# A perceiver block on one core: tokens normalised and transposed one body ahead, a feature product behind the scores, four exponentials for five

**Profile.** The page is one execution under the profiler, slowest core; times in us unless marked ns, Lnnn a source line. Parts: engine busy times, 40 slices in busy tenths (PEclk is TensorE's granted clock), DMA queues, the critical chain, the costliest instruction groups (busy, mean ns, idle before and its releaser), DMA issues. The chain is left out here.

```text
span 1480.4 us, 30102 instructions
## 1 busy us (share of the span) xinstructions
PE 1241.2 (84%) x10481; PEld 752.9 (51%) x10482; DVE 772.5 (52%) x1602; ACT 349.3 (24%) x799; POOL 762.1 (51%) x610
## 2 busy tenths in 40 slices
PE   1898988998989998988989687986649999999960
PEld 0333333343333343333457465764538888888850
DVE  4456456456456456456359666887573222233241
ACT  2321133321223321233145121222301111111110
POOL 1134443334443244443149466886696886833880
PEclk9899999999999999999989898997779999999985
DMA  8533555334555333555054598332104443414252
GB/s 291 215 111 146 186 191 190 130 112 149 184 191 191 126 124 139 184 192 185 36 201 142 182 349 286 109 114 91 58 14 142 146 145 142 143 61 143 85 158 98
DMA packets 98084, 225.27 MB, mean 152 GB/s; under 512 B 12616, under 2 KB 29128, under 8 KB 93936
## 3 DMA queue, kind: packets, MB, share of 16 engines
q1 hardware_dynamic: 88304, 191.03, 37.4%
q0 software_dynamic: 9200, 32.51, 6.3%
q10 hardware_dynamic: 528, 1.05, 0.2%
HBM read 179.21 MB, written 45.35 MB: 152 GB/s over the span
## 5 line engine op out<-in xcount | busy, mean ns | idle before, releaser
L338 POOL TENSOR_TENSOR wb<-w,hcb 128x2048 f32<-128x2048 f32 x30 | 107.5, 3603 | 231.4 <-DVE hcb L644 231.4
L388 PE MATMUL S<-ctxT,x 32*64 32x416 f32 (+1 forms) x4096 | 184.0, 508 | 13.3 <-DVE ctxT L594 13.3
L388 PEld LDWEIGHTS S<-ctxT,x 32*64 32x64 f32 x4096 | 107.9, 132 | 90.9 <-issue 42.3
L577 DVE STREAM_TRANSPOSE ctxT<-ctx_one 128x1024 f32<-128x1024 f32 x128 | 147.4, 1209 | 0.0
L414 PE MATMUL O<-ctx_one,probsT 128*64 128x512 f32 (+1 forms) x576 | 144.7, 639 | 0.0
L342 POOL TENSOR_TENSOR wb<-wb,x 128x2048 f32<-128x2048 f32 x30 | 135.3, 4530 | 0.0
L531 ACT ACTIVATE ctxT<-S,nmx 128x512 f32<-128x512 f32 (+2 forms) x80 | 41.0, 528 | 359.9 <-DVE nmx L607 359.9
L1878 POOL TENSOR_TENSOR w_high<-w_low,f_zero 128x2048 fp32r<-128x2048 f32 x21 | 96.7, 4606 | 35.8 <-DMA w_low<-_L_ffn_gate_up_proj_dram 24.5
L330 POOL TENSOR_TENSOR xb<-x_sb,bqv_b 128x512 f32<-128x512 f32 x16 | 20.4, 1274 | 170.3 <-DMA x<-xb 170.3
L601 DVE TENSOR_REDUCE mx<-S 128x1 f32<-128x832 f32 x16 | 16.4, 1025 | 173.6 <-PE S L388 173.6
L489 ACT ACTIVATE x<-S,w2R,w3R 128x128 f32<-128x128 f32 x256 | 91.5, 453 | 55.0 <-PE S L379 55.0
(11 more groups left out here) (289 smaller groups left out, 2648.1 us busy)
## 6 DMA issues: line engine op xcount, KB each, us to landing
ctx_one<-in_ctx_dram SPq DMA_DIRECT2D x128, 512.0 KB, 5.1
x<-in_ctx_dram SPq DMA_DIRECT2D x16, 1024.0 KB
ctx_two<-in_ctx_dram SPq DMA_DIRECT2D x16, 1024.0 KB, 9.6
w_low<-_L_ffn_gate_up_proj_dram POOLq DMA_DIRECT2D x10, 1024.0 KB, 8.3
f_xt<-routed_x SPq DMA_DIRECT2D x39, 256.0 KB, 2.7
routed_y<-f_yt SPq DMA_DIRECT2D x39, 256.0 KB, 2.1
w_low<-_L_ffn_gate_up_proj_dram SPq DMA_DIRECT2D x6, 1024.0 KB, 8.6
routed_y<-zero SPq DMA_DIRECT2D x23, 256.0 KB, 4.6
```

Source lines behind the costliest of these rows:

```text
L338: pool.tensor_tensor(wb[:, b], w3[:], hcb[:, :, b, None].to_broadcast([P, C, D]), ALU.mult).then_inc(wb_step, 1)
L388: last = pe.matmul(S[64 * b:64 * b + 64, a, 0:tiles * Q], qr[a * Q:(a + 1) * Q, k, 64 * b:64 * b + 64], ctxT[a * Q:(a + 1) * Q, 0:tiles, b ...
L577: return dve.transpose(ctxT[:, pos:pos + 2, b], src[:, i:i + 2, :].rearrange("p t (k r) -> p t k r", r=Q))
```

**Starting point.**

| | us |
|---|---|
| median of 3 runs | 1485.23 (1482.28 to 1487.17) |
| the profiled execution, its time | 1482.13 |
| its span | 1480.4 |
| TensorE (PE) busy | 1241.2 (84%) |
| VectorE (DVE) busy | 772.5 (52%) |
| ScalarE (ACT) busy | 349.3 (24%) |
| GpSimd (POOL) busy | 762.1 (51%) |
| scores, L388, 16 pairs | 184.0 |
| value products from `ctx_one`, L414, 16 pairs | 144.7 |
| products L395 with `hqT` / with `f3` | 60.4 / 59.0 |

**Computes.**

```python
def _L0_xattn_ref(encoder_hc, decoder_hq, w_sim, b_sim, W_qv, b_qv):
    d = encoder_hc.shape[-1]
    w1, w2, w3 = (w_sim[:d], w_sim[d:2 * d], w_sim[2 * d:])
    Sim = (encoder_hc @ w1)[:, :, None] + (decoder_hq @ w2)[:, None, :] + jnp.einsum('bid,bjd->bij', encoder_hc * w3, decoder_hq) + b_sim[0]
    A = jax.nn.softmax(Sim, axis=2)
    hq_hat = jnp.einsum('bij,bjd->bid', A, decoder_hq)
    Batt = jax.nn.softmax(jnp.max(Sim, axis=2), axis=1)
    hc_bar = jnp.einsum('bi,bid->bd', Batt, encoder_hc)[:, None, :]
    hc_hat = jnp.broadcast_to(hc_bar, encoder_hc.shape)
    feats = jnp.concatenate([encoder_hc, hq_hat, encoder_hc * hq_hat, encoder_hc * hc_hat], axis=-1)
    return feats @ W_qv + b_qv
...
x = x + _L0_xattn_ref(_layernorm(x, axis=-1), ctx_1024, ...)      # x: (32, 64, 512), ctx_1024: (32, 1601, 512)
x = x + _L0_attn_ref(_layernorm(x, axis=-1), ...)
x = x + _L0_ffn_ref(_layernorm(x, axis=-1), ...)
```

**Patch.**

- `norm` for the tokens of the pair after next runs ahead of the exponentials on ScalarE. TensorE transposes them at the body's end into the last bank of `S` (`turn_tokens`), and ScalarE copies them to `hcT` there (`tokens`); they no longer use a `T` bank, and the probs change banks.
- The four blocks of `spread_queries` go in two groups: two at tile 2 of the values, two behind the values.
- `brow` is multiplied in at tile 5 of the values, not at 10, and the exponential of `erow` goes ahead of the first queries on ScalarE.
- The product with `f3` goes behind the scores; the product with `wb` is cut in two, with the first two groups of transposed probs between the halves.
- VectorE transposes the fourth context part ahead of `f3`; the sum of the exponentials and three of the four early context transposes go ahead of `add_x` and of the drain of the third group of probs.
- The first two exponentials are one, so there are four.

```diff
-AT_AFTER = [1, 2, 5, 5]
-EXPS = 5
+AT_AFTER = [1, 1, 4, 4]
+EXPS = 4
...
-    if front:
-        bank[0].append("hc")
...
-        bank[q % 2].append(f"probs{q}")
+        bank[(q + 1) % 2].append(f"probs{q}")
...
+            def turn_tokens(f):
+
+                pe.wait_ge(hc_ready, f + 1)
+                pe.wait_ge(exp_done, EXPS * f)
+                for c in range(C):
+                    last = pe.transpose(S[:, QUADS - 1, c * P:(c + 1) * P], tok_rows[:, c * P:(c + 1) * P], ident[:])
+                last.then_inc(hcT_full, 1)
+
+            def spread_queries(f, fs, blocks):
+
+                pe.wait_ge(hcT_ready, f + 1)
+                for e in blocks:
...
+            def own_product(p, s, chunks):
+
+                for c in chunks:
+                    for b in range(2):
+                        last = pe.matmul(Y[64 * b:64 * b + 64, :], hcT[s][:, c, 64 * b:64 * b + 64], wb[:, b, c, :],
+                                         start=False, stop=(c == C - 1))
                 return last
...
                     if n == 2 and step != "last":
-                        spread_queries(p + 1, 1 - s, p, step)
+                        spread_queries(p + 1, 1 - s, (0, 1))
...
-                    if n == 10:
+                    if n == 5:
 
                         pe.wait_ge(x1_ready, p)
                         pe.wait_ge(brow_ready, p + 1)
...
                 front, back = step != "last", step != "first"
-                f = p + 1
-                if front:
-                    pe.wait_ge(hc_ready, f + 1)
-                    turn_tile(0, "hc", tok_rows, p, step)
+                f, fs = p + 1, (1 - s) if back else 0
+                half = C // 2
                 if back:
                     values(p, s, step)
-                else:
-                    pe.wait_ge(spread_ready, QUADS)
-                    spread_queries(f, 0, p, step)
-                if back:
+                    if front:
+                        spread_queries(f, fs, (2, 3))
                     pe.wait_ge(hqh_ready, p + 1)
                     turn_tile(0, "hqh", tok_rows, p, step)
                     if first(p):
                         pe.wait_ge(w12_in, 16)
                     pe.wait_ge(hcb_step, p + 1)
                     pe.wait_ge(hqT_ready, p + 1)
-                    product(hqT, 0, True, False)
-                    pe.wait_ge(t_free[0], turn(0, "hqh", p, step) + 1)
-                    product(f3, C, False, False)
+                    product(hqT, 0, range(C), True)
+                else:
+                    pe.wait_ge(spread_ready, QUADS)
+                    turn_tokens(f)
+                    spread_queries(f, fs, range(QUADS))
                 if front:
                     pe.wait_ge(turned, len(PARTS_ONE) * (f + 1))
                     pe.wait_ge(q_ready, DB * (f + 1))
                     scores().then_inc(qk_done, 1)
                 if back:
+                    pe.wait_ge(t_free[0], turn(0, "hqh", p, step) + 1)
+                    product(f3, C, range(C), False)
                     pe.wait_ge(wb_step, 4 * (p + 1))
-                    for c in range(C):
-                        for b in range(2):
-                            last = pe.matmul(Y[64 * b:64 * b + 64, :], hcT[s][:, c, 64 * b:64 * b + 64], wb[:, b, c, :],
-                                             start=False, stop=(c == C - 1))
-                    last.then_inc(y_done, 1)
+                    own_product(p, s, range(half))
                 if front:
-                    for q in range(len(AT_TILES)):
-                        turn_probs(q, p, step)
+                    turn_probs(0, p, step)
+                    turn_probs(1, p, step)
+                if back:
+                    own_product(p, s, range(half, C)).then_inc(y_done, 1)
+                if front:
+                    turn_probs(2, p, step)
+                    turn_probs(3, p, step)
+                if loads is not None:
+                    turn_tokens(f + 1)
...
+            def tokens(f, fs):
+
+                act.wait_ge(hcT_full, f + 1)
+                if later(f, 2):
+                    act.wait_ge(y_done, f - 1)
+                act.copy(hcT[fs][:], S[:, QUADS - 1, :].rearrange("p (c i) -> p c i", c=C)).then_inc(hcT_ready, 1)
+
...
+                if back:
+                    act.wait_ge(t_free[1], turn(1, "trow", p, step) + 1)
+                    act.wait_ge(brow_ready, p)
+                    act.activation(erow[:], erow[:], ACT.Exp).then_inc(erow_ready, 1)
+                else:
+                    tokens(f, 0)
                 if front:
...
                     queries(f, 0)
                     queries(f, 1)
...
                 if front:
+                    queries(f, 2)
+                    queries(f, 3)
+                if loads is not None:
+
+                    act.wait_ge(s1_ready, f + 1)
+                    norm(f + 1)
+                if front:
...
-                    exp(0, 0, QUADS, 4, 4, Q)
-                    exp(1, 0, QUADS, 8, 4, Q)
-                    exp(2, 0, full, TAIL_POS, 1, Q)
-                    exp(3, full, full + 1, TAIL_POS, 1, JTAIL % Q)
-                    exp(4, 0, QUADS, 0, 4, Q)
+                    exp(0, 0, QUADS, 4, 8, Q)
+                    exp(1, 0, full, TAIL_POS, 1, Q)
+                    exp(2, full, full + 1, TAIL_POS, 1, JTAIL % Q)
+                    exp(3, 0, QUADS, 0, 4, Q)
                     drain_probs(act, copy, 1, p, step)
                     drain_probs(act, copy, 3, p, step)
                 if loads is not None:
-
-                    act.wait_ge(s1_ready, f + 1)
-                    norm(f + 1)
+                    tokens(f + 1, s if back else 1)
...
                     turn_part(f, 2)
+                    turn_part(f, 3)
                 if back:
 
                     dve.wait_ge(hqT_ready, p + 1)
                     dve.wait_ge(hcb_done, p + 1)
                     dve.tensor_tensor(f3[:], hcT[s][:], T[0][:].rearrange("p (c i) -> p c i", c=C),
                                       ALU.mult).then_inc(t_free[0], 1)
-                if front:
-                    turn_part(f, 3)
...
                         turn_ahead(f + 1, s if back else 1, loads, (0,))
+                    drain_probs(dve, copy, 0, p, step)
+                    dve.wait_ge(exp_done, EXPS * (f + 1))
+                    dve.tensor_reduce(zsum[:], z4[:], axis=AX.X, op=ALU.add).then_inc(z_done, 1)
+                    dve.wait_ge(z_done, f + 1)
+                    dve.wait_ge(hqh_ready, f)
+                    dve.reciprocal(rz[:], zsum[:]).then_inc(rz_ready, 1)
+                    if loads is not None:
+                        turn_ahead(f + 1, s if back else 1, loads, (1, 2, 3))
                 if back:
                     add_x(p, s)
                 if front:
-                    drain_probs(dve, copy, 0, p, step)
-                    if loads is not None:
-                        turn_ahead(f + 1, s if back else 1, loads, (1,))
                     drain_probs(dve, copy, 2, p, step)
-                    if loads is not None:
-                        turn_ahead(f + 1, s if back else 1, loads, (2, 3))
...
```

More of the change, by code:

```diff
@@ L140, in cross_attention @@
         nmx = sb("nmx", [P, 1])
-        z5 = sb("z5", [P, EXPS])
+        z4 = sb("z4", [P, EXPS])
         zsum = sb("zsum", [P, 1])
@@ L175, in cross_attention @@
         q_full, q_ready = sem("q_full"), sem("q_ready")
+        hcT_full, hcT_ready = sem("hcT_full"), sem("hcT_ready")
         s1_ready = sem("s1_ready")
@@ L364, in turn_probs @@
                 n0, n = AT_TILES[q]
+                bank = (q + 1) % 2
                 pe.wait_ge(exp_done, EXPS * (p + 1) + AT_AFTER[q])
-                fill(q % 2, f"probs{q}", p, step)
+                fill(bank, f"probs{q}", p, step)
                 for i in range(n):
@@ L369, in turn_probs @@
                     rows = tile_rows(pos)
[L370 to L375, removed]
+                    last = pe.transpose(T[bank][0:rows, i * P:(i + 1) * P], probs[:, pos * P:pos * P + rows], ident[:])
+                last.then_inc(t_full[bank], 1)
+            def turn_tokens(f):
+                pe.wait_ge(hc_ready, f + 1)
                 pe.wait_ge(exp_done, EXPS * f)
-                for e in range(QUADS):
+                for c in range(C):
[4 more added lines that the diff above has]
+                for e in blocks:
                     rows = slice(e * Q, (e + 1) * Q)
@@ L390, in scores, with product @@
                 return last
-            def product(lhsT, w, start, stop):
-                for c in range(C):
-                    last = pe.matmul(Y[:], lhsT[:, c, :], w12[:, w + c, :], start=start and c == 0, stop=stop and c == C - 1)
+            def product(lhsT, w, chunks, start):
+                for c in chunks:
+                    pe.matmul(Y[:], lhsT[:, c, :], w12[:, w + c, :], start=start and c == 0, stop=False)
+            def own_product(p, s, chunks):
+                for c in chunks:
+                    for b in range(2):
```

(41 more changed lines are left out.)

**Effect.** New time over old: 1.0223, so slower.

The changed kernel takes 1516.19 us (median of 9 runs, 1509.37 to 1525.56), the kernel before 1484.55 us over its 10 runs: slower, ratio 1.0223 with a 95% interval of 1.0194 to 1.0251. The profiled execution took 1518.1 us, its span is 1516.3 us, 35.9 more than before.

The account below looks back on a forecast made before the run. TensorE was taken as mostly busy, held back by VectorE's last context tiles and ScalarE at the body's end. A body of 22.9 + 11.3 + 10.3 = 44.5 us saves 0.5, about 8 us over 15: 1476 us, range 1458 to 1489.

Parts of the forecast that it names:

- its sum: One loop body: 22.9 us from values to scores, 11.3 us scores, 10.3 us tail, together 44.5 us.
- the 2.4 us that were to be won ahead of the scores: From the first value product to the scores: the start was to move from 25.3 to 22.9 us.
- What the context data costs ahead of the scores: Ahead of the scores: part 3 lands some 19 us after the values, transposes take 2.4 + 1.3, scores start near 22.9.
- The clock: In the scores: counted at 11.3 us; a lower TensorE clock after 1.5 us idle was named only for a slower end.
- The tail: Behind the scores: 3.7 (f3), 3.5 (last factor), 2 (probs) and 1 (tokens), about 10.3 us against 8.4.
- The baseline: One body of the kernel before: 45.0 us, from 25.3 to the scores, 11.3 of scores and 8.4 of tail.
- The forecast body of 44.5 us: The changed loop body: 22.9 + 11.3 + 10.3 us, 0.5 us less than before.
- The sentence on how it could end slower: Late drain holding back tcol, and lower TensorE clock after idle: 0.8 us a body more, 1497 us; slower had chance 0.14.

**Why the prediction was wrong.**

The main cause of the slowdown is the place of the product with `f3` (the f3 product), which the change moved behind the scores. In the kernel before it filled most of the time in which TensorE must wait for the last context part in `ctxT`; behind the scores it no longer does. TensorE then idles 3.7 us a body ahead of the scores (55.5 us over 15 bodies), and the scores behind take 204.9 us instead of 184.0, since part of them runs at the lower clock. With that product alone put back ahead of the scores, and everything else as changed, the kernel took 1474.42 us instead of 1516.19; with that product alone moved in the kernel before it took 1539.24 us instead of 1483.0 (one run of each).

The prediction was 1476 us, faster, with 1489 as its upper end. Two steps of its sum failed. It counted the scores at full speed, 11.3 us, behind an idle stretch of TensorE that it expected itself, and they took 12.9 us on average. And it let them start 1.6 us too early, as the last context part comes later than it said. So the 2.4 us that were to be won ahead of the scores were 0.5, for 1.1 us more in the tail behind them. With the f3 product put back the scores started 24.1 us after the values, without it 24.5: taking it away from there won nothing. Point by point, with means over 15 bodies:

- **What the context data costs ahead of the scores.** It said that the scores must wait for all four context parts, and that this keeps most of the gain. That mechanism was right. The size was off: it let the scores start 22.9 us after the first value product, and they started 24.5 us after it (24.8 in one body looked at closely). In that body the fourth part's transposes began 21.2 us after the values (355.13 less 333.98), where the prediction had about 19: a load issued 11.7 us after the values that lands 7 us later. The last load was issued 13.0 us after the values, and VectorE could go on 8.1 us after that. The 7 us had been read from loads issued from 331.5 to 334.6 us, and most of the fourth part's were issued behind these, up to 335.7. In the later issue stands the 1.1 us for which the row `tcol` waits for VectorE's late drain of the third probs group. With that drain moved ahead the scores started 1.2 us earlier, 23.2 us after the values, and the kernel took 1506.61 us. With half the reloads left out the wait vanished and the kernel took 1449.43 us, so it is the loads that bind here. TensorE itself was ready after 20.8 us, not 21.4, so that the idle stretch was 3.7 us and not 1.5.
- **The clock.** The sum took the scores at 11.3 us. They took 12.9 us on average, and up to 13.9 in the bodies behind the first. The prediction named the lower clock only in its sentence on how the change could end slower. Filled with useless matmuls, the same stretch cost less: the scores went back to 11.4 us, a body became 1.4 us shorter, and the kernel took 1497.85 us. This is the step that failed outright: an idle stretch that the change makes, which the sum itself worked out as 1.5 us, was taken to cost only its own length.
- **The tail,** from the end of the scores to the next values. Forecast 10.3 us, measured 9.3. TensorE works through it without a wait: the product behind the scores did hide the row maxima and exponentials, for which TensorE waited 1.87 us in each body when the product was put back, and the wait for normalised tokens (1.25 us in the body read before) was gone.
- **The baseline.** It took a body as 45.0 us from one whose first value products ran slow (1.97 us, in the next body 1.08; the granted clock was 0.53 from 322.4 to 326 us). The next took 43.6 us, and the mean of 15 is 44.7. A gain of 0.5 us a body was thus 0.2.
- **Together.** The forecast body of 44.5 us, with 1.6 us for the later scores, 1.6 for their length and 1.0 less for the tail, is 46.7 us, as measured. With only one of the first two the sum would give 45.1 us, still more than the 44.7 of before.
- **The sentence on how it could end slower** (1497 us) named two mechanisms, the late drain that holds back `tcol` and the clock after the idle stretch. Both are there. It priced the two at 0.8 us a body over the kernel before (1485 us and 15 times 0.8), which is 1.4 us over the forecast of 1476; the body came out 2.0 us over the kernel before. The measured time lies on that side, and its size was missed there too.

The rest of the change, taken together, is not what costs, though its late drain takes some 10 us where the f3 product stands behind the scores. Tokens ahead of the exponentials, `brow` at tile 5, the queries in two groups and the four exponentials, with the f3 product at its old place and the late drain still in, gave 1474.42 against 1485.31 us, 0.64% faster (0.44 to 0.85%).

The granted clock of the scores was 1.00 where TensorE came to them busy, and 0.82 and 0.87, a mix of the levels 1.2 and 2.4 GHz, in bodies where it had idled 4.06 and 2.90 us. Behind 3.45 us of idle it was 1.00 in one body, so an idle stretch did not always bring the lower level. The Trainium skill, TensorE: Matmul & The Clock Gate, in Part 1: The HAM clock gate (the "warmup" mystery), says that "the default state is throttled, and activity releases the throttle"; the trace agrees.

**What to carry to other kernels.**

Before moving work off the path ahead of a wait, ask what else ends that wait. If a load or another engine ends it, the work was free where it stood, and moved it costs its length elsewhere, less what it hides there (here 1.1 us of 3.7 stayed), and the wait stays as idle time. Price an idle stretch of TensorE with the clock of what follows it: here 3.7 us of idle brought 1.3 us more in the scores. If an engine must wait for data, put the work that needs none of it there, and look first whether any step upstream (here a drain behind three transposes) makes the load start later.

**What the runs showed of the hardware.**

- The length of the idle stretch alone did not decide whether the scores ran slow. In the changed kernel the scores behind 3.45, 3.54, 3.42 and 3.15 us of idle took 11.42 us, and those behind 2.90 us took 13.1, those behind 2.76 us 12.8. The same order of work so takes a different time from body to body. The changed kernel's runs spread over 16 us (1509 to 1526), the kernel before's over 6; that this comes from the clock is likely and not shown. The Trainium skill, TensorE: Matmul & The Clock Gate, says in Part 1 that the moment at which the rate changes is not tied to the kernel's own start and varies from run to run; these rows agree with that, but do not prove it.
- More work made a kernel faster: 3.6 us of useless matmuls in each body took 18 us off the whole (1516.19 to 1497.85).
- The clock may fall behind a shorter wait too. With the f3 product back at its place, TensorE waited 1.87 us for the exponentials in each of the 15 bodies behind the first. From the end of the scores to the values it took 9.47 us in one body, at a granted clock of 0.82, and 7.83 us in another, at 1.00, with the same work and the same wait. Such slow tails stood in 4 of the 15 bodies.
